# Vision transformer tower on one core: image sums as one four-column matmul, and the fifth pair of maxima ahead of the second layer's first group

## The edit

Each image sum (mean, then variance) was two matmuls that accumulate over the row tiles, with two result columns; now one matmul over all 128 partitions gives four columns, one for each row tile and image, and VectorE adds the two tiles with a reduction. The rows 69 to 127 of the second tile are zero in the operands, which are cleared at the start; the deviations are now written per row tile, so that they stay zero. VectorE has three instructions there for the mean where it had two, and two for the variance where it had one, with waits on semaphores between them. On TensorE the fifth pair of maxima (step 4) stands between the transposition of the normalised rows (`xt2`) and the second layer's first group, where it had stood behind that group.

```diff
--- before.py
+++ after.py
@@ -207,6 +207,7 @@
         sq_img = sb("sq_img", [P, 2, IMGS])
         e_img = sb("e_img", [P, 2, IMGS])
         mean_img = sb("mean_img", [P, IMGS])
+        var_sum = sb("var_sum", [P, IMGS])
         var_img = sb("var_img", [P, IMGS])
         rstd_img = sb("rstd_img", [P, IMGS])
 
@@ -282,7 +283,8 @@
         split_done = sem2("split_done")
         mhigh_done, mrest_done, mmid_done, msplit_done = (sem(f"m{x}_done") for x in ("high", "rest", "mid", "split"))
         bst1_done, mvimg_done = sem("bst1_done"), sem("mvimg_done")
-        sq_done, e_done = sem("sq_done"), sem("e_done")
+        dev_done, sq_done, e_done = sem("dev_done"), sem("sq_done"), sem("e_done")
+        varimg_done = sem("varimg_done")
         rstdimg_done = sem("rstdimg_done")
         eps_added, epsy_added = sem2("eps_added"), sem("epsy_added")
         xd_done = sem("xd_done")
@@ -448,8 +450,7 @@
                     for b in range(IMGS):
                         pool.wait_ge(xd_done, IMGS * (i + 2) + b + 1)
                         nc.gpsimd.tensor_tensor(image(xw, b), image(xd, b), lnw, ALU.mult).then_inc(xw_done, 1)
-                    k, count = B.job("var")
-                    pool.wait_ge(read[k], count)
+                    pool.wait_ge(varimg_done, i + 3)
                     nc.gpsimd.tensor_tensor(rstd_img[:], var_img[:], minus_half[:, 0:IMGS],
                                             ALU.pow).then_inc(rstdimg_done, 1)
                     pool.wait_ge(rstdimg_done, i + 3)
@@ -625,7 +626,7 @@
                 nc.vector.memset(val[s][:, :, :, DH:2 * DH], 1.0)
             for t in (xT[0][1], xT[1][1], aT[1], fT[1]):
                 nc.vector.memset(t[DB:P, :, :], 0.0)
-            for t in (mv_img, *mv, tok_next, att, h2, down, yn, maxes):
+            for t in (mv_img, dev_img, *mv, tok_next, att, h2, down, yn, maxes):
                 nc.vector.memset(t[:], 0.0)
             nc.vector.memset(probs[64:P, :, 1, :, :], 0.0)
             nc.vector.memset(eps[:], LN_EPS)
@@ -729,14 +730,15 @@
                 if step == 8:
                     k, count = B.job("mean")
                     dve.wait_ge(full[k], count)
-                    nc.vector.tensor_copy(mean_img[:], work[k][:, 0:IMGS])
-                    nc.vector.tensor_tensor(dev_img[:], mv_img[:, :, :, 0],
-                                            work[k][:, 0:IMGS].unsqueeze(1).broadcast_to((P, 2, IMGS)),
-                                            ALU.subtract).then_inc(read[k], 1)
+                    nc.vector.tensor_reduce(mean_img[:], work[k][:, 0:2 * IMGS].rearrange("p (t b) -> p b t", t=2),
+                                            AX.X, ALU.add).then_inc(read[k], 1)
+                    dve.wait_ge(read[k], count)
+                    for T, R in enumerate(ROWS):
+                        nc.vector.tensor_tensor(dev_img[0:R, T, :], mv_img[0:R, T, :, 0], mean_img[0:R, :],
+                                                ALU.subtract).then_inc(dev_done, 1)
 
                 if step == 9:
-                    k, count = B.job("mean")
-                    dve.wait_ge(read[k], count)
+                    dve.wait_ge(dev_done, 2 * (i + 3))
                     nc.vector.tensor_tensor(sq_img[:], dev_img[:], dev_img[:], ALU.mult).then_inc(sq_done, 1)
                 if step == 10:
                     dve.wait_ge(sq_done, i + 3)
@@ -745,8 +747,11 @@
                 if step == 15:
                     k, count = B.job("var")
                     dve.wait_ge(full[k], count)
-                    nc.vector.tensor_scalar(var_img[:], work[k][:, 0:IMGS], LN_EPS, None,
-                                            ALU.add).then_inc(read[k], 1)
+                    nc.vector.tensor_reduce(var_sum[:], work[k][:, 0:2 * IMGS].rearrange("p (t b) -> p b t", t=2),
+                                            AX.X, ALU.add).then_inc(read[k], 1)
+                    dve.wait_ge(read[k], count)
+                    nc.vector.tensor_scalar(var_img[:], var_sum[:], LN_EPS, None, ALU.add).then_inc(varimg_done, 1)
+
             def add_rows(B, name, b, dst, other):
 
                 k, count = B.job(f"{name}_{b}")
@@ -1014,10 +1019,7 @@
 
             def image_sum(B, name, rhs):
                 k, ps = begin(B, name)
-                for T in range(2):
-                    last = nc.tensor.matmul(ps[:, 0:IMGS], avg[0:ROWS[T], :], rhs(T),
-                                            start=T == 0, stop=T == 1)
-                last.then_inc(full[k], 1)
+                nc.tensor.matmul(ps[:, 0:2 * IMGS], avg, rhs, start=True, stop=True).then_inc(full[k], 1)
 
             def embed(B, b, maxima):
 
@@ -1073,10 +1075,11 @@
                     embed(B, 1, None)
                 if B.c1:
                     transposed(B, "xt2", xn1, lambda n: pe.wait_ge(xn_done[0], NT * i + n + 1))
+                if B.a:
+                    for_maxima(maxima_2, 4)
                 if B.c1:
                     groups(B, 1, (0,))
                 if B.a:
-                    for_maxima(maxima_2, 4)
                     for_maxima(maxima_2, 5)
                 if B.c1:
                     groups(B, 1, (1,))
@@ -1087,10 +1090,10 @@
                         groups(B, 1, (2,))
                     if B.e and step == 2:
                         pe.wait_ge(mvimg_done, NT * (i + 3))
-                        image_sum(B, "mean", lambda T: mv_img[0:ROWS[T], T, :, 0])
+                        image_sum(B, "mean", mv_img[:, :, :, 0])
                     if B.e and step == 11:
                         pe.wait_ge(e_done, i + 3)
-                        image_sum(B, "var", lambda T: e_img[0:ROWS[T], T, :])
+                        image_sum(B, "var", e_img[:].rearrange("p t b -> p (t b)"))
 
                 whole_core(B, 1, (1, i - 1, B.cores + int(B.c1), B.rings(1)) if B.c2 else None,
                            maxima_2, work_2)
```

## The program it belongs to

```python
tokens = concat(cls, einsum('npi,di->npd', patches, W_map) + b_map) + positional     # 197 x 192
mean = jnp.mean(tokens, axis=(-2, -1), keepdims=True)
var = jnp.var(tokens, axis=(-2, -1), keepdims=True)
x = (tokens - mean) / jnp.sqrt(var + LN_EPS) * ln_w + ln_b
h = tokens + attention_per_head(x, Wq, bq, Wk, bk, Wv, bv)
h = h + attn(_layernorm(h), w_attn, b_attn, w_proj, b_proj)
h = h + ffn(_layernorm(h), W1, b1, W2, b2, Wo, bo, gamma, beta)
```

## Where the time went without the edit

| what | value |
|---|---|
| time, median of 3 (lowest to highest) | 4164.66 us (4164.46 to 4165.16) |
| profiled execution: its own time, its span | 4162.02 us, 4160.2 us |
| granted TensorE clock, mean share of full speed | 0.987 |
| TensorE matmuls busy | 3979.1 us (96%) |
| VectorE busy | 2844.3 us (68%) |
| ScalarE busy | 2490.4 us (60%) |
| GpSimd busy | 2117.6 us (51%) |
| chain that ended last: TensorE / VectorE / ScalarE / issue | 70% / 9% / 9% / 7% |

### Profiler output for the unedited kernel

How to read it: one execution, slowest core, us unless ns; L and a number is a source line. 1 busy time by engine, 2 the same in 40 slices (tenths; PEclk the granted TensorE clock), 3 DMA queues, 4 the chain that set the end, 5 groups by cost and what they waited for, 6 DMA issues and landing times.

```text
span 4160.2 us, 118697 instructions
## 1 busy us (share of the span) xinstructions
PE 3979.1 (96%) x37256; PEld 2933.9 (71%) x37256; DVE 2844.3 (68%) x8798; ACT 2490.4 (60%) x6081; POOL 2117.6 (51%) x2759
## 2 busy tenths in 40 slices
PE   6999999999999999999999999999999999999986
PEld 4677777777777777777777777777777777777763
DVE  3676676677676776776776776776766766766762
ACT  1466666666666566566566666666666666666654
POOL 3454554554554555555555555555555555555532
PEclk8999999999999999999999999999999999999997
DMA  3445445545545545545544544554554554454431
GB/s 100 85 78 90 84 74 90 86 72 90 88 71 89 83 79 87 81 82 85 82 83 82 83 85 79 83 87 79 81 89 80 79 88 83 77 89 84 75 53 27
DMA packets 384896, 337.45 MB, mean 81 GB/s; under 512 B 51792, under 2 KB 376528, under 8 KB 376528
## 3 DMA queue, kind: packets, MB, share of 16 engines
q1 hardware_dynamic: 384848, 336.83, 49.3%
HBM read 81.23 MB, written 19.37 MB: 24 GB/s over the span
## 4 chain that ended last, share of the span: by engine, by line
PE 70%; DVE 9%; ACT 9%; issue 7%; POOL 3%; SPq 1%; DVEq 0%; DMA 0%; ACTq 0%; POOLq 0%
PE work L1030 12%; PE av_bank L944 11%; PE work L929 9%; PE mx_bank L893 9%; PE work L988 8%; PE work L999 7%; PE work L955 5%; ACT probs L511 3%; PE work L975 3%; DVE maxes L653 3%; PE work L1132 2%; PE work L1010 2%; ACT xn L553 2%; POOL rstd L400 2%; DVE bst L709 1%
## 5 line engine op out<-in xcount | busy, mean ns | idle before, releaser
L653 DVE TENSOR_REDUCE maxes<-mx_bank 128x2 f32<-128x394 f32 (+1 forms) x3072 | 1635.6, 559 | 653.2 <-PE mx_bank L893 640.2
L511 ACT ACTIVATE probs<-work 128x394 f32<-128x394 f32 (+1 forms) x3072 | 1333.8, 499 | 436.7 <-PE work L929 427.2
L893 PE MATMUL mx_bank<-stack_k,stack_q 96*128 96x197 bf16 (+1 forms) x6144 | 1020.8, 253 | 48.3 <-DVE maxes L653 19.7
L929 PE MATMUL work<-stack_q,stack_k 99*128 99x197 bf16 (+1 forms) x6144 | 959.8, 252 | 24.9 <-ACT probs L511 19.4
L383 POOL TENSOR_TENSOR parts<-rest,ones 128x394 bf16<-128x394 f32 x384 | 323.5, 842 | 967.8 <-DVE rest L696 967.8
L893 PEld LDWEIGHTS mx_bank<-stack_k,stack_q 96*128 96x128 bf16 (+1 forms) x6144 | 545.0, 107 | 303.6 <-DVE maxes L653 162.1
L929 PEld LDWEIGHTS work<-stack_q,stack_k 99*128 99x128 bf16 (+1 forms) x6144 | 524.6, 105 | 273.7 <-ACT probs L511 183.6
L944 PE MATMUL av_bank<-probs,val 128*32 128x197 f32 x12288 | 660.9, 336 | 9.6 <-ACT probs L511 1.3
L1030 PE MATMUL work<-const,xin 128*128 128x192 f32 (+1 forms) x3072 | 543.8, 327 | 0.7 <-DVE down_b L643 0.7
L1030 PEld LDWEIGHTS work<-const,xin 128*128 128x128 f32 (+1 forms) x3072 | 455.7, 166 | 27.8 <-DVE down_b L643 1.2
L944 PEld LDWEIGHTS av_bank<-probs,val 128*32 128x32 f32 x12288 | 321.8, 109 | 201.9 <-ACT probs L511 70.4
(11 more groups left out here) (120 smaller groups left out, 5879.0 us busy)
## 6 DMA issues: line engine op xcount, KB each, us to landing
xin<-x_dram SPq DMA_DIRECT2D x64, 1182.0 KB, 5.2
stack_q<-parts SPq DMA_DIRECT2D x768, 98.5 KB, 3.6
stack_k<-parts SPq DMA_DIRECT2D x768, 98.5 KB, 5.0
stack_q<-parts SPq DMA_DIRECT2D x768, 49.2 KB, 4.4
stack_k<-parts SPq DMA_DIRECT2D x768, 49.2 KB, 2.4
out_dram<-res SPq DMA_DIRECT2D x64, 192.0 KB
out_dram<-res SPq DMA_DIRECT2D x64, 103.5 KB
const<-const_dram SPq DMA_DIRECT2D x1, 3683.0 KB, 11.7
```

Source lines behind the costliest of these rows:

```text
L511: nc.scalar.activation(probs[0:ROWS[T], q % 2, T, 2 * hp:2 * hp + 2, :], sc_bank[step % len(RING)][0:ROWS[T], 0:2 * S].rearrange("p (h s) ...
L653: nc.vector.tensor_reduce(maxes[0:ROWS[T], 2 * b + T, h:h + 2], mx_bank[step % 2][0:ROWS[T], 0:2 * S].rearrange("p (h s) -> p h s", h=2), ...
L893: last = nc.tensor.matmul(mx_bank[step % 2][0:ROWS[T], h * S:(h + 1) * S], part(stack_q[s], KS, h0 + h, b, COLS[T]), part(stack_k[s], KS, ...
L929: last = nc.tensor.matmul(sc_bank[step % len(RING)][0:ROWS[T], h * S:(h + 1) * S], part(stack_k[s], KM, h0 + h, b, COLS[T]), part(stack_q[ ...
```

## Expected

TensorE, busy for 96% of the span, was taken to bound the kernel. 4165 + 69 (moved pair's delay) - 17 (image sums) - 10 (absorption) gave about 4207 us, range 4182 to 4234 us.

## Measured

New time over old: 1.0129, so slower.

| what | before | after |
|---|---|---|
| time, median | 4164.73 us | 4217.67 us |
| ratio after / before, 95% interval | | 1.0129 (1.0115 to 1.0143) |
| span of the profiled execution | 4160.2 us | 4216.1 us |
| granted TensorE clock, mean | 0.987 | 0.987 |
| TensorE matmuls busy | 3979.1 us (96%) | 3962.8 us (94%) |

The changed kernel is 53 us slower. TensorE works 16 us less and is idle more. The page of the changed kernel: busy times, the chain that ended last, and the group of the pairs of maxima (busy, mean ns, then the idle time before them and what ended it).

The account below looks back on a forecast made before the run.

Parts of the forecast that it names:

- The wait: Moved fifth pair, second layer's first group: waits for VectorE's third reduction, group 1.3 us later, 0.18 us back, +69 us.
- That TensorE doesn't pass a waiting pair: At the moved pair: TensorE executes in order, so the group starts only behind it, near 2052.83 instead of 2051.53.
- The image sums: Mean and variance sums: one full-height matmul takes half of 0.39 us, -25 us over 64 units; counted only -17 us.
- this loss: VectorE's two small additional instructions at the image sums, with completion waits: reason to count -17 us instead of -25 us.
- The absorption: Following core: VectorE and ScalarE enter with less backlog, absorbing about 10 us of the delay.
- The other side: Third reduction mostly reached before transposition ends: pair fills 0.23 us gap, both parts save, near 4130 us; chance faster 0.07.

Follow-up runs that it names:

- the changed kernel with VectorE's short sums: Changed kernel, but VectorE reads only two of four columns, with the former kernel's instructions for mean and variance, second tile's rows left out: 4202.75 us, ratio 1.0091.

## Review

### Why the prediction was right, and where a term was off

The main cause of the 53 us is a wait of TensorE, 1.36 us in each pass, for a reduction of VectorE. TensorE may write a pair of maxima once VectorE has reduced the pair two before it. The moved, fifth pair needs the third one's reduction, and VectorE does that only behind the second image's embedding, statistics and aggregates. The second layer's first group of matmuls, which now stands behind the pair, waits with it, though its input, ScalarE's copy, was ready 1.2 us before TensorE went on. With the pair moved alone the kernel took 4233.4 us against 4165.2 us; with the whole change kept and only the third reduction put ahead of the embedding it took 4136.5 us.

- The wait. I read it from the timelines before: the transposition ends at 2051.31, the third reduction near 2052.6. I foretold a group that starts 1.3 us later and 0.18 us given back at the old place, +69 us in 63 passes. Measured: 1.32 us later, and +68.3 us with the move alone; the wait occurs in 62 passes, one fewer than I counted. Right in mechanism and size.
- That TensorE doesn't pass a waiting pair. The Trainium skill, PSUM — Partial Sum Buffer, section "Engine vs sequencer instructions", states that matmuls start and complete in program order, while a weight load may overlap matmuls in flight. The trace agrees: the copy ended at 2080.49, the group's first matmul started at 2081.85, behind the pair.
- The image sums. I counted -17 us. On top of the moved pair they gave 52.9 - 68.3 = -15.4 us (each kernel against the runs of the kernel before beside it); with the sums changed alone -8.2 us. TensorE's gain was larger than foretold (0.39 us to 0.16 us for each sum), but one of the two gains was lost: with VectorE's additional instructions taken out (and with them the second tile's rows of both sums, which that kernel leaves out of its result) the changed kernel took 4202.8 us, 15 us less. VectorE needs 0.34 us instead of 0.13 us around the mean, in a stretch where it is VectorE that releases TensorE. I had priced this loss at 8 us; it was 15 us here. Gain and loss were both put too low, and that they nearly cancel, -17 us against -15.4 us, is luck.
- The absorption. I took 10 us off because VectorE and ScalarE would enter the following core with less backlog. This step failed. The offset of 1.11 us between the kernel before and the changed one was the same right behind the first group and up to the mean's sum, and the kernel with the pair moved alone still had 1.10 us of it behind the variance's sum. The other engines were as late as TensorE: beside the mean's sum VectorE's reduction of maxima and ScalarE's exponentials also start 1.11 us later after the transposition's start than in the kernel before, so nobody caught up. Without this term the sum would have been 4217 us; that it would then lie within 1 us of the measured 4217.7 us owes something to the luck of the sums' term.
- The other side (the pair fills ScalarE's copy time, near 4130 us) didn't occur, but it is near what this place gives once the reduction comes first: 4136.5 us.

What also fell is my explanation after the result. The changed timeline has a new wait of the scores' weight loads for ScalarE right behind the mean's sum, of just the size of the lost gain, and I took it for the cause. Without VectorE's additional instructions that wait stays and the 15 us come back all the same. Why the sums alone gave only 8.2 us instead of 15.4 us is seen in the traces and not tested by a run: VectorE took 0.46 us around the mean there, 0.12 us more than in the changed kernel, and 0.12 us in 62 passes is 7 us. The longer time is a subtraction that ends with an instruction of GpSimd, in all 64 units there and in 3 of 64 in the changed kernel.

### What to carry to other kernels

Before work is moved into a short gap of an in-order engine, look up which release it waits for and when the other engine gets to it: here a filler of 0.18 us for a gap of 0.23 us brought a wait of 1.36 us. The remedy was on the other engine, where the awaited reduction fitted into an idle time of 0.9 us ahead of the embedding. And a wait that newly appears behind a change isn't yet its cost: follow the engine to its next wait, which may absorb it.

### What the runs showed of the hardware

A VectorE addition on 128x2 values became six times as long beside GpSimd once it read SBUF. Adding epsilon took 0.14 us where it read PSUM (the changed kernel with VectorE's short sums), 160 ns at most although GpSimd was at work at the start of 63 of its 64 executions. In the changed kernel it reads SBUF, and its median over 64 executions is 918 ns, with 168 ns the shortest. VectorE's timeline, then GpSimd's:

```profile
2093.92 0.15 DVE L750 TENSOR_REDUCE var_sum<-work 128x2 f32<-128x4 f32 x1
2094.11 0.92 DVE L753 TENSOR_SCALAR var_img<-var_sum 128x2 f32<-128x2 f32 x1
```
```profile
2093.04 1.95 POOL L452 TENSOR_TENSOR xw_xl<-xd_xg,const 128x384 f32<-128x384 f32 x2
```
It ends at 2095.03, GpSimd's two multiplications at 2094.99; in 62 of the 64 executions the addition took 684 to 923 ns and ended within 0.03 us of the end of a multiplication. The Trainium skill, SBUF — State Buffer, section "Who interferes with whom", states that VectorE and GpSimd share a pair of ports as an exclusive lock: a tensor_scalar in a two-port mode contends for it, and so does a VectorE instruction with two SBUF inputs where GpSimd's reads SBUF. The trace agrees in time: the tensor_scalar ends with GpSimd's work, though no row shows its mode. The first subtraction with two SBUF inputs did so too in the kernel with the sums changed alone: it took 0.28 us and ended at 2121.69, GpSimd's instruction at 2121.67. In the changed kernel the 0.77 us more for the addition cost no time, since the timelines of TensorE stay 0.87 us apart before and behind it.
